# Per-phase division of B products, decays, skip term and u, and half the out projection plus z by VectorE, in a bidirectional selective-scan block

### What does this kernel compute?

```python
def _mamba(x, in_proj, conv_w, conv_b, x_proj, dt_w, dt_b, A_log, Dv, out_proj):
    xz = einsum('bld,ed->ble', x, in_proj); xi, z = split(xz, 2)
    xc = silu(depthwise_conv4(xi, conv_w) + conv_b)              # D_INNER = 256
    dt, Bm, Cm = split(einsum('ble,fe->blf', xc, x_proj), [8, 24])   # 16 states
    delta = softplus(einsum('blr,er->ble', dt, dt_w) + dt_b)
    A = -exp(A_log)
    def step(h, (xt, dt_, bt, ct)):
        h = exp(dt_[..., None] * A) * h + dt_[..., None] * bt[:, None, :] * xt[..., None]
        return h, einsum('bdn,bn->bd', h, ct)
    y = scan(step) + xc * Dv
    return einsum('ble,de->bld', y * silu(z), out_proj)

h = tokens(x)                                  # (64, 250, 128)
q = layernorm(h)
f, b = _mamba(q, forward), flip(_mamba(flip(q), backward))
h = h + layernorm((f + b) * 0.5 + q) * ln_g + ln_b
out = h + layernorm(h)
```

### Which lines change?

- Which pairs of states go by w tiles, on which engine and at which steps, now depends on the phase: the first (W_ACT0, W_POOL0), odd, even, and the last (W_ACT7, with no w on GpSimd). In all there are 264 w tiles on ScalarE (256 before), 64 on GpSimd (64) and 46 B products on VectorE (48). No w tiles are made ahead of the first phase any more.
- The decays run ahead by 1 to 5 units, by a table for each kind of phase, where it was 2 throughout.
- For the first three chunks VectorE makes `0.5 * out projection + z` in one pass over PSUM (`sum_z`, two instructions); before, ScalarE halved (two instructions) and GpSimd added z (one).
- VectorE makes the second half of u for phases 1, 4 and 6, in GpSimd's place.
- In phases 1 and 3 VectorE adds the skip term into PSUM (two instructions a phase) in place of a matmul with a diagonal matrix (two a phase).
- The dt projection contracts over 41 rows (32 of them zero weights) in place of 9.
- Most of the side work stands at other steps. `MERGED`, `AFFINE_BY_DVE` and `LAST_C` are off or empty.

```diff
-DA_AHEAD = 2
+DA_STEPS0 = (2, 1, 4, 3, 3, 2, 2, 5, 4, 3, 3, 2, 1, 2, 2, 2)
+DA_STEPS1 = (3, 2, 3, 2, 2, 1, 2, 4, 4, 3, 3, 2, 1, 2, 3, 3)
+DA_STEPS2 = (2, 1, 3, 2, 2, 1, 2, 5, 4, 4, 4, 3, 2, 2, 2, 2)
+DA_STEPS7 = (2, 1, 3, 2, 2, 1, 2, 5, 4, 3, 3, 3, 2, 3, 2, 2)
 LAG = 4
-SILU_FILL = 2
+MERGED_FILL = 2
+SILU_FILL = 14
+LAST_WARM = 0
 WARM_BEFORE, WARM_BETWEEN, WARM_TURN, WARM_SPLIT, WARM_FILL = 22, 13, 4, 3, 4
 
-C_ON_DVE = (TOTAL - 2, TOTAL - 1)
+LAST_C = ()
+C_ON_DVE = tuple(n for n in range(TOTAL - UNITS, TOTAL) if n % UNITS in LAST_C or n >= TOTAL - 2)
+MERGED = False
+SKIP_BY_DVE = (1, 3)
...
-CONV = ((place(0, 0), place(0, 2), place(1, 1), place(1, 1)), (place(1, 1), place(1, 1), place(1, 1), place(1, 1)))
-CONV1 = ((place(0, 0), place(1, 1), place(2, 1), place(3, 1)), (place(0, 2), place(1, 2), place(2, 2), place(3, 2)))
-LATE, LATE_SILU, LATE_U = 2, 0, 0
-GATE, XPROJ, BT, DT = (place(1, 2), place(2, 1)), place(3, 1), place(4, 2), (place(6, 0), place(5, 1))
-Y, UT = (place(8, 0), place(10, 2)), (place(13, 1), place(12, 0))
-TURN, TURN1, TOKENS, TOKENS1 = (0, place(13, 0)), (0, place(14, 2)), (1, place(15, 1)), place(9, 1)
-TAIL = ((0, place(14, 1)), (0, place(15, 1)))
+CONV = ((place(0, 2), place(0, 2), place(1, 0), place(1, 1)), (place(1, 2), place(1, 2), place(1, 2), place(1, 2)))
+CONV1 = ((place(0, 0), place(2, 1), place(3, 2), place(4, 0)), (place(0, 1), place(2, 2), place(3, 2), place(3, 2)))
+LATE, LATE_SILU, LATE_U = 2, 1, 0
+GATE, XPROJ, BT, DT = (place(2, 1), place(2, 1)), place(3, 1), place(4, 2), (place(6, 1), place(6, 2))
+Y, UT = (place(8, 0), place(8, 1)), (place(13, 1), place(10, 2))
+TURN, TURN1, TOKENS, TOKENS1 = (0, place(14, 0)), (0, place(14, 2)), (1, place(12, 1)), place(10, 1)
+TAIL = ((0, place(15, 0)), (1, place(0, 0)))
 LAST_SKIP, LAST_OUT = 12, 14
 
-FETCH, FETCH2, TOKENS1_COPY = (1, 13), 14, 9
-
-YT, SILU, XPROJ_COPY, BT_COPY, SOFTPLUS, UT_COPY = (4, 5), 3, 4, 5, 6, (12, 11)
-TURN_COPY, NORM_Z, OUT_HALF = (0, 11), (0, 8), ((0, 15), (1, 0))
-TURN1_COPY, NORM_Z1 = (0, 14), (0, 12)
-TOKENS_COPY, NORM_Q, NORM_OUT = (1, 15), (1, 4), (1, 10)
-
-GATED0, GATED1 = 9, 11
-STATS_Z1, STATS_Z, STATS_Q, STATS_OUT = (0, 11), (0, 3), (1, 1), (1, 9)
-
-PARTS, U0, U1 = 4, 7, 9
-ROOT_Z1, ROOT_Z, ROOT_Q, ROOT_OUT = (0, 11), (0, 6), (1, 3), (1, 9)
-SHIFT_Z1, SHIFT_Z, SHIFT_Q, SHIFT_OUT = (0, 10), (0, 6), (1, 2), (1, 8)
-ADD_Z, RESIDUAL, STORE = (1, 0), (1, 4), (1, 14)
-
-
-
-
-W_ACT = {2: [(-2, 4), (-1, 4)], 4: [(3, 5), (5, 3)], 6: [(6, 6), (8, 2)], 7: [(7, 2), (9, 3), (10, 3)]}
-
-BETWEEN = ('stats_out',)
-W_POOL = {5: [(2, 1), (3, 5), (6, 2)]}
-TURNED = sorted([*W_ACT, *W_POOL])
+FETCH, FETCH2, TOKENS1_COPY = (1, 15), 13, 9
+
+YT, SILU, XPROJ_COPY, BT_COPY, SOFTPLUS, UT_COPY = (4, 5), 3, 4, 5, 6, (13, 11)
+TURN_COPY, NORM_Z, OUT_HALF = (0, 15), (0, 12), ((0, 15), (1, 1))
+TURN1_COPY, NORM_Z1 = (0, 15), (0, 14)
+TOKENS_COPY, NORM_Q, NORM_OUT = (1, 12), (1, 4), (1, 14)
+
+GATED0, GATED1 = 8, 9
+STATS_Z1, STATS_Z, STATS_Q, STATS_OUT = (0, 11), (0, 5), (1, 1), (1, 11)
+
+PARTS, U0, U1 = 5, 8, 9
+ROOT_Z1, ROOT_Z, ROOT_Q, ROOT_OUT = (0, 12), (0, 7), (1, 2), (1, 12)
+SHIFT_Z1, SHIFT_Z, SHIFT_Q, SHIFT_OUT = (0, 11), (0, 11), (1, 1), (1, 13)
+ADD_Z, RESIDUAL, STORE = (1, 0), (1, 8), (1, 15)
+
+
+
+
+W_ACT0 = {4: [(1, 8)], 6: [(5, 3), (7, 5)], 7: [(8, 2), (9, 2), (10, 4)]}
+W_ACT1 = {3: [(-2, 2), (-1, 2), (1, 4)], 4: [(3, 2), (4, 3), (5, 3)], 6: [(5, 3), (7, 5)], 7: [(7, 2), (9, 3), (10, 3)]}
+W_ACT2 = {3: [(-2, 2), (-1, 2), (0, 4)], 4: [(3, 2), (4, 3), (5, 3)], 6: [(5, 8)], 7: [(7, 2), (8, 3), (9, 1), (10, 2)]}
+W_ACT7 = {2: [(-2, 4), (-1, 4)], 3: [(0, 4), (1, 4)], 4: [(2, 4), (3, 4)], 5: [(4, 4), (5, 4)], 6: [(6, 3), (7, 5)], 7: [(8, 4), (9, 4)]}
+
+BETWEEN = ('gated', 'stats_out')
+W_POOL0 = {2: [(0, 8)], 5: [(3, 8)]}
+W_POOL1 = {5: [(1, 8)]}
+W_POOL2 = {5: [(1, 8)]}
+W_POOL7 = {}
+SUM_BY_DVE, AFFINE_BY_DVE, SUM_STEP, CENTRE_STEP, AFFINE_STEP, BIAS_STEP = (0, 1, 2), (), (1, 0), (1, 2), (1, 4), (1, 0)
+U_BY_DVE, U_STEP = (1, 4, 6), 10
+
+
+def by_phase(first, odd, even, last):
+
+    return [first] + [odd if m % 2 else even for m in range(1, PHASES - 1)] + [last]
+
+
+W_ACT = by_phase(W_ACT0, W_ACT1, W_ACT2, W_ACT7)
+DA_STEPS = by_phase(DA_STEPS0, DA_STEPS1, DA_STEPS2, DA_STEPS7)
+W_POOL = by_phase(W_POOL0, W_POOL1, W_POOL2, W_POOL7)
+TURNED = [(m, r) for m in range(PHASES) for r in sorted([*W_ACT[m], *W_POOL[m]])]
 
 
 def w_made(m, r):
 
-    same = W_POOL if r in W_POOL else W_ACT
-    return m * len(same) + len([v for v in same if v <= r])
+    same = W_POOL if r in W_POOL[m] else W_ACT
+    return len([v for v in TURNED if v <= (m, r) and v[1] in same[v[0]]])
+
+
+def chunks_with_factors(n, c):
+
+    return len([q for q in range(c) if not (n == 1 and q in AFFINE_BY_DVE)])
+
+
+def decays_upto(n):
+
+    return min(n + DA_STEPS[n // UNITS][n % UNITS], TOTAL - 1) if n >= 0 else DA_STEPS[0][0] - 1
...
-                pe.matmul(m[:, 0:TC], dtw[DT0:XR + 1, p % 2, db * 128:(db + 1) * 128], dbl[p % 2][DT0:XR + 1, :],
+                pe.matmul(m[:, 0:TC], dtw[64:XR + 1, p % 2, db * 128:(db + 1) * 128], dbl[p % 2][64:XR + 1, :],
...
-                m = m_ps[bank_of("y", p, db)]
+                skipped = p not in SKIP_BY_DVE
+                m = m_ps[bank_of("y", p, db)] if skipped else bank("y", p, db)
                 pe.wait_ge(yt_ready, 2 * p + db + 1)
                 for j in range(NT):
-                    mm = turned(m[:, j * TP:(j + 1) * TP], yts[db][:, j * 128:(j + 1) * 128], TP, first=False,
-                                last=j == NT - 1)
+                    mm = turned(m[:, j * TP:(j + 1) * TP], yts[db][:, j * 128:(j + 1) * 128], TP,
+                                first=not skipped and j == 0, last=j == NT - 1)
                 mm.then_inc(job_filled, 1)
...
-                if r in TURNED:
-                    if r in W_POOL:
+                if (p, r) in TURNED:
+                    if r in W_POOL[p]:
...
-            for n in range(DA_AHEAD):
+            for n in range(decays_upto(-1) + 1):
...
-                    if n + DA_AHEAD < TOTAL:
-                        decay(n + DA_AHEAD)
+                    for da_n in range(decays_upto(n - 1) + 1, decays_upto(n) + 1):
+                        decay(da_n)
...
-                    if i > 0 and (d, k) == OUT_HALF[0]:
+                    if i > 0 and (d, k) == OUT_HALF[0] and i - 1 not in SUM_BY_DVE:
                         out_half(i - 1, 0)
-                    if i > 0 and (d, k) == OUT_HALF[1]:
+                    if i > 0 and (d, k) == OUT_HALF[1] and i - 1 not in SUM_BY_DVE:
                         out_half(i - 1, 1)
...
-                    if front and k == U1 + late_u(m):
+                    if front and k == U1 + late_u(m) and m + 1 not in U_BY_DVE:
                         make_u(m + 1, 1)
                     if i > 0:
-                        if (d, k) == ADD_Z:
+                        if (d, k) == ADD_Z and i - 1 not in SUM_BY_DVE:
                             add_z(i - 1)
...
+            dve.memset(dtw[64:DT0], 0.0).then_inc(setup_ones, 1)
...
+            def sum_z(c):
+
+                if c > 0:
+                    dve.wait_ge(out_ready, c)
+                for part in range(2):
+                    dve.wait_ge(job_filled, filled_at("tail", c, part))
+                    rows = slice(2 * part, 2 * part + 2)
+                    m = m_ps[bank_of("tail", c, part)][0:TP, 0:2 * DM].rearrange("p (j n) -> p j n", j=2)
+                    dve.scalar_tensor_tensor(s[:, rows, :], m, 0.5, z[c % 3][:, rows, :], ALU.mult,
+                                             ALU.add).then_inc(drained[bank_of("tail", c, part)], 1)
...
+                if p in SKIP_BY_DVE:
+                    dve.scalar_tensor_tensor(y, xc[p % 3][:, db, :], dskip[:, d, db:db + 1], y, ALU.mult,
+                                             ALU.add).then_inc(skipped_in, 1)
+                    dve.wait_ge(skipped_in, 2 * SKIP_BY_DVE.index(p) + db + 1)
...
+                if m + 1 in U_BY_DVE and due("u", U_STEP):
+                    make_u(m + 1, 1)
...
+                if i > 0 and i - 1 in SUM_BY_DVE and due("sum_z", *SUM_STEP):
+                    sum_z(i - 1)
```

More of the change, by code:

```diff
@@ L111, in w_ops @@
     found = []
-    for r in sorted(W_ACT):
-        for phase, at in ((m, k), (m + 1, k - UNITS)):
+    for phase, at in ((m, k), (m + 1, k - UNITS)):
+        for r in sorted(W_ACT[phase]) if phase < PHASES else ():
             done = 0
-            for step, count in W_ACT[r]:
-                if step == at and phase < PHASES:
+            for step, count in W_ACT[phase][r]:
+                if step == at:
                     found += [(phase, r, n) for n in range(done, done + count)]
@@ L124, in w_before @@
     found = []
-    for r in sorted(W_ACT):
+    for r in sorted(W_ACT[0]):
         done = 0
-        for step, count in W_ACT[r]:
+        for step, count in W_ACT[0][r]:
             if step < 0:
@@ L134, in w_index @@
 def w_index(m, r):
```

(67 more changed lines are left out.)

65 lines of the change are left out of this document (42 added, 23 removed).

### Where does the old version spend its time?

How to read it: one execution, slowest core, us unless ns; L and a number is a source line. 1 busy time by engine, 2 the same in 40 slices (tenths; PEclk the granted TensorE clock), 3 DMA queues, 4 the chain that set the end, 5 groups by cost and what they waited for, 6 DMA issues and landing times.

```text
span 434.9 us, 7094 instructions; the slowest of 8 cores (431.7 to 434.9 us)
## 1 busy us (share of the span) xinstructions
PE 392.5 (90%) x2436; PEld 294.8 (68%) x2436; DVE 375.7 (86%) x335; ACT 375.2 (86%) x721; POOL 371.5 (85%) x271
## 2 busy tenths in 40 slices
PE   8989799999999999999799999999789999479980
PEld 3434568656885699767685679677665789368880
DVE  2769837978998989989898999988998999898974
ACT  1589987999999999999999999999999999892811
POOL 0047857999998999889999999999999999999940
PEclk9998959999999979999999999999999999887996
DMA  7443404542347233511333313411346244342300
GB/s 191 102 138 56 92 4 98 124 102 68 79 97 166 58 83 105 102 48 49 97 98 118 93 61 113 115 49 54 93 112 126 72 97 96 95 92 52 116 4 24
DMA packets 14226, 38.46 MB, mean 88 GB/s; under 512 B 1528, under 2 KB 5606, under 8 KB 14191
## 3 DMA queue, kind: packets, MB, share of 16 engines
q1 hardware_dynamic: 13936, 37.88, 35.5%
q10 hardware_dynamic: 255, 0.13, 0.1%
HBM read 36.72 MB, written 1.28 MB: 87 GB/s over the span
## 4 chain that ended last, share of the span: by engine, by line
PE 37%; POOL 24%; issue 15%; ACT 13%; DVE 9%; POOLq 0%; DVEq 0%; ACTq 0%
POOL hc L1201 18%; PE y_ps L525 10%; PE g_ps L525 8%; DVE hc L1322 5%; ACT da L1025 5%; PE m_ps L582 4%; ACT w L969 3%; POOL w L1190 2%; PE y_ps L531 2%; PE m_ps L616 2%; PE m_ps L600 2%; ACT L1011 2%; POOL u L1174 1%; PE m_ps L608 1%; PE m_ps L639 1%
## 5 line engine op out<-in xcount | busy, mean ns | idle before, releaser
L1322 DVE TENSOR_TENSOR_SCAN hc<-da,g_ps 128x1000 f32<-128x1000 f32 x126 | 277.0, 2226 | 25.5 <-PE g_ps L525 14.3
L1201 POOL TENSOR_TENSOR hc<-hc,c_all 128x1000 f32<-128x1000 f32 x126 | 289.2, 2320 | 9.6 <-DVE hc L1322 9.3
L1025 ACT ACTIVATE da<-delta,a_neg 128x498 f32<-128x498 f32 x256 | 163.3, 700 | 0.0
L525 PEld LDWEIGHTS y_ps<-ident,hc 128*125 128x125 f32 x1024 | 129.7, 194 | 18.9 <-issue 13.5
L525 PE MATMUL y_ps<-ident,hc 128*125 128x128 f32 x1024 | 138.2, 280 | 0.0
L969 ACT ACTIVATE w<-ut,bt 125x256 f32<-125x256 f32 x256 | 110.7, 497 | 0.3
L525 PE MATMUL g_ps<-ident,w 125*128 125x125 f32 x640 | 88.2, 283 | 15.7 <-DVE hc L1322 14.8
L525 PEld LDWEIGHTS g_ps<-ident,w 125*128 125x128 f32 x640 | 74.0, 147 | 23.5 <-DVE hc L1322 20.8
L1308 DVE TENSOR_TENSOR g_ps<-u,g_ps 128x1000 f32<-128x1000 f32 x48 | 57.1, 1189 | 10.3 <-PE g_ps L733 10.1
L582 PE MATMUL m_ps<-zt,convw 128*128 128x500 f32 x120 | 55.7, 598 | 0.0
L582 PEld LDWEIGHTS m_ps<-zt,convw 128*128 128x128 f32 x120 | 22.3, 194 | 20.4 <-issue 19.3
(11 more groups left out here) (98 smaller groups left out, 328.2 us busy)
## 6 DMA issues: line engine op xcount, KB each, us to landing
c_all<-c_rows SPq DMA_DIRECT2D x64, 500.0 KB, 4.7
xin<-x_t SPq DMA_DIRECT2D x3, 375.0 KB, 6.6
c_all<-conv_w SPq DMA_DIRECT2D x2, 512.0 KB, 7.7
out<-out_sb SPq DMA_DIRECT2D x3, 250.0 KB
xin<-x_t SPq DMA_DIRECT2D x2, 187.5 KB, 5.0
hc<-in_w SPq DMA_DIRECT2D x2, 128.0 KB, 4.4
inw<-in_w SPq DMA_DIRECT2D x2, 128.0 KB
outw<-out_w SPq DMA_DIRECT2D x1, 256.0 KB
```

The costliest lines, as they stand in the source:

```text
L525: return pe.matmul(dst, src, ident[0:rows, 0:rows], start=first, stop=last, is_transpose=True, skip_group_check=True)
L1025: op = act.activation(states(da[n % RING])[j].rearrange("p (s t) -> p s t", s=SC)[:, :, 1:T], steps, ACT.Exp, scale=a_neg[:, p % 2, db, 2 ...
L1201: pool.tensor_tensor(hc, hc, c_all[:, pair % CRING].rearrange("p n t -> p (n t)"), ALU.mult).then_inc(hc_ready, 1)
L1322: dve.tensor_tensor_scan(dst, da[n % RING][:], across(g_ps[n % 2]), 0.0, ALU.mult, ALU.add).then_inc(scanned, 1)
```

### How fast was the old version?

| | |
|---|---|
| time, median of 3 runs | 437.34 us (437.06 to 437.46) |
| time of the profiled execution | 437.14 us |
| its span, slowest core (all cores) | 434.9 us (431.7 to 434.9) |
| granted TensorE clock, slowest core | 0.949 |
| TensorE matmul / load busy | 392.5 / 294.8 us |
| VectorE busy | 375.7 us |
| ScalarE busy | 375.2 us |
| GpSimd busy | 371.5 us |

### Faster or slower?

About level: a run takes 0.46% less time than it did.

The time fell from 437.13 to 435.41 us (medians of 20 executions each). The ratio is 0.9954, 95% interval 0.9939 to 0.997; that is about 2.0 us. One execution of the changed kernel took 468.87 us, with one die at a lower granted clock, and most executions of the experiments were some 10 to 20 us longer in the same way; no comparison of times rests on these. The profiled execution of the changed kernel took 432.0 us, the shortest of its 20, with spans of 427.7 to 429.8 us.

What follows compares the result with a forecast made beforehand. GpSimd was taken to bound 220 to 375 us, and waits with no engine full 35 to 97 us. Gains of 3 + 0.5 + 2.5 + 1.5 = 7.5 us gave 430.0 us, range 425.5 to 435.5.

Steps and rivals of the forecast that it cites:

- That GpSimd sets the pace in the middle: From 220 to 375 us: GpSimd, busy 154.2 of 155 us, bounds the kernel; relieving it by 5.0 us gains about 3.
- the stretch before it: From 97 to 220 us: GpSimd loses 2.5 us of work, ScalarE 0.7, VectorE gains about 5; counted gain 0.5 us.
- the 5 us: From 220 to 375 us: GpSimd sheds two additions of z (1.27 us each) and two second u (1.25 each), 5.0 us.
- That u costs VectorE some 0.8 us: From 220 to 375 us: two u moved to VectorE, estimated by their columns at 0.8 us each.
- That the eight w tiles leaving ScalarE at the head give 2.5 us: At the head: eight w tiles move from ScalarE to a little-used GpSimd, gaining about 2.5 of 3.3 us.
- That the last phase gives 1.5 us: Last phase: GpSimd makes no w tiles, VectorE two B products fewer, no next phase to prepare; gain about 1.5 us.
- The strongest way to the other side: From 97 to 220 us: VectorE's side work and ScalarE's bunches cost over 1 us in eight phases; about 439 us; slower 0.09.

### Why the forecast had the right direction and the wrong size

The forecast was 430.0 us, 7.5 us less than before, in a range of 425.5 to 435.5; the time fell by 2.0 us, to 435.41, at the very edge of the range (ratio 0.9954, 0.9939 to 0.997). The direction was right in part by luck: the forecast had most of the gain in the middle of the kernel, where the change lost, and the two ends gained twice what it had for them. A phase is one pass over a chunk in one direction; a core makes eight, 0 to 7, of 41 to 54 us. In each of its 16 units VectorE scans and GpSimd then makes the C product of the scan. The claims, one by one:

1. **That GpSimd sets the pace in the middle, so that taking 5 us from it leaves 3 us of gain, and 3.5 with the stretch before it. Wrong in sign, and the costliest step.** GpSimd was relieved, but phases 1 to 6 went from 284.3 to 289.5 us at full clock. GpSimd was busy for 154.2 of 155 us, but VectorE, which hands it every scan, waited only 6.4 us in the same stretch, and never for GpSimd directly. With one thing moved in the kernel before, the second half of the product u (delta times xc) from GpSimd to VectorE in phases 3 and 5, both went from 49.2 to 51.0 us. In phase 3 VectorE worked 1.9 us more, its waits stayed at 3.0 us, and GpSimd merely ran less far behind the scans at the end of the phase (3.3 us for 6.0). So VectorE's work and its waits for TensorE and ScalarE made the length of the phase, and GpSimd's relief bought nothing. In the changed kernel the same two phases took 51.0 us as well, with VectorE at 48.2 us of work for 45.3 and at 1.9 us of waits for 3.1. The count behind the 5 us was off too: of the two u counted from 220 to 375 us one lies before it, at 216 us, which makes it 3.8.

2. **That u costs VectorE some 0.8 us, by its columns. Mis-sized: it took 1.86 us in phase 0 and 2.35 and 2.37 us in phases 3 and 5.** Each began while GpSimd's C product was running and ended 0.54 us after that product's end, and in phase 3 GpSimd's following C product took 2.72 us from start to start in place of 2.25. How long u takes goes by what is left of GpSimd's instruction: the first u of the kernel began 0.64 us into a GpSimd instruction of 1.01 us and took 0.90 us, and with GpSimd at rest, on one core of the kernel before with u moved, it took 0.66. So the 0.8 us were near enough for VectorE alone, and the term left out was the wait for GpSimd. VectorE's product reads two tensors in SBUF. Its passes for the sum and the skip term read one tensor in PSUM and one in SBUF and took 0.41 and 0.72 us beside GpSimd's products, no more than passes of about the same size at the two ends of the kernel, where GpSimd stands still (0.42 and 0.74 us). The Trainium skill, "SBUF — State Buffer", section "Who interferes with whom", states this as a rule: a VectorE instruction with two SBUF inputs and a GpSimd instruction that reads SBUF exclude each other for the whole instruction, and whoever issues second waits. By that rule the trace agrees, with 2.35 us for the u that began 0.48 us into a C product against 0.66 for one with no GpSimd instruction beside it. The Trainium skill's "Perfetto Trace Analysis", section "GPSIMD Engine Instruction", advises to time GpSimd by the spacing of starts, which is how 2.25 and 2.72 were taken.

3. **What VectorE's new work and the new order cost together.** With u given back to GpSimd in the changed kernel phase 5 fell from 51.0 to 50.2 us; with the sum `0.5 * out projection + z` given back to ScalarE and GpSimd phases 3 and 5 fell from 51.0 to 50.6 and phase 7 from 41.5 to 41.0. The one pass over PSUM is thus a small loss, 1.3 us over the three chunks. With all of VectorE's new work undone (u, sum and skip term) phases 1 to 6 still took 288.2 us, 1.3 less than after the change and 3.9 more than before it. That is no clean split. Where u went back to GpSimd, TensorE stood still for it for 2.7 to 2.8 us in phases 3 and 5 (0.7 before) and VectorE then waited 1.4 us that the changed kernel does not have; so up to 2.8 of the 3.9 us belong to the undoing. What is left comes with the new order as a whole (the dt projection over 41 rows stayed in too, but its matmuls take as long as over 9, 0.58 and 0.68 us): from there, putting back the old shares of w tiles gave 294.6 us, the old decays 289.0 and the old steps of the side work 297.9 (the first and the last with clock drops in them). Which tables cost it together stays open.

4. **That the eight w tiles leaving ScalarE at the head give 2.5 us. Right in kind, at half the size.** Phase 0 fell from 54.0 to 48.7 us, and with the eight tiles alone given back to ScalarE it took 53.4 to 53.7. They were priced at their own 3.3 us. But with ScalarE late TensorE also paused 4.0 us for the silu and then made the gates at half clock (3.4 us of it), so that VectorE waited 5.8 us and not 2.3 at unit 6. The first scan starts at the same time in both kernels (28.7 us), and the delay shows six units later.

5. **That the last phase gives 1.5 us. At half the size too.** It fell from 44.6 to 41.5 us; with the odd phases' shares of w tiles put back it took 44.1 to 44.4. VectorE's two B products of 1.19 us, fewer by the new shares, would make 2.4 us of that; that they count in full is argued from the sizes and was not measured by itself.

6. **What had no term: the time is that of the slowest of eight cores.** Core 7 went from 432.4 to 428.1 us, which with the 2.2 us outside the span would be about 430. But every execution's slowest core decides. In the 19 executions of the changed kernel that the ratio is taken from, 60 of 152 core spans were under 429 us and 33 were 432 or more, at mean granted clocks of 0.975 and 0.964, and the median of the slowest was 433.2. The slowest core of the profiled execution before was at 434.9. So 4.3 us gained by a core were 2.0 us in the time. How much a drop can cost a core was seen directly: 10.2 us at half clock made the same phase 50.2 us and not 46.7.

The sum, then: +5.2 in the middle (forecast -3.5), -5.3 at the head (-2.5), -3.1 in the last phase (-1.5), together -3.2 us on clean phases, -4.3 on a whole core (the old kernel had one more short drop in it), and -2.0 in the time. **The main cause of the small gain is that VectorE and not GpSimd set the length of the middle phases that were to gain:** the second half of u, moved to VectorE alone in the kernel before, made phases 3 and 5 1.8 us longer each (49.2 to 51.0), as much as the whole change did, and these 3.6 us are most of the 5.2 that ate into the 8.4 us gained at the two ends. The other 1.6 us, nearly all in phases 1, 4 and 6, are not explained; in phase 4 (46.8 to 47.7 us) it isn't VectorE's new work, as it took 47.8 us without it.

The strongest way to the other side, that VectorE's side work between scans and ScalarE's bunches of w tiles cost over 1 us in each of the eight phases and the kernel takes 439 us, had named the right place in VectorE, but charged it to all phases and left out what the ends gained.

### What carries over to other kernels?

When one engine is busy all the time, look at what its neighbour in the loop waits for before moving work to it: if that is only a few per cent, and none of it for the busy engine, the neighbour already sets the time, and the work moved to it is added to the time. Price an elementwise product of two SBUF tensors moved to VectorE from a row where GpSimd runs beside it, and give VectorE the passes that read PSUM and at most one SBUF tensor. Undoing one part inside a new schedule can bring in a wait of its own, so look for new waits before calling the rest of the loss the schedule's. Schedules of several tables are to be judged whole: here each old table put back alone made the kernel slower or left it the same, while the head and the tail were gains by themselves.

### What did the runs show of the hardware?

- A product of two SBUF tensors on VectorE (128x500) took 0.66 us with no instruction of GpSimd beside it and up to 2.40 us beside one, by how much of GpSimd's was left when it began: it always ended 0.53 to 0.55 us after that instruction. GpSimd's C product that began beside its end took 2.73 to 2.79 us in place of 2.3.
- The granted clock dropped to half for 3.4, 6.8, 10.2, 13.7 or 17.1 us at a time, at places that differed between cores with the same program. What that cost differed: 6.8 and 10.2 us of it in phase 2 cost 2.7 and 3.5 us with the sum given back, but in phase 2 of the kernel before 3.4 us cost nothing (46.8 us with and without) and 6.8 us 1.1. The changed kernel lost the 13.7 us drop that seven of the eight cores of the old one had from 52 to 54 us on; on core 7 it began at 51.8 us, in a pause of TensorE of 2.6 us.
- In one run the granted clock was 0.81 for 161 us in all eight cores at once, while TensorE was busy for 50.3 of 51 us in phase 2; phases 1 to 3 then took 53.7, 51.4 and 55.4 us. With the old steps of the side work it was 0.81 for 4 to 15 us on every core. What caused it is open.
- The dt projection took as long over 41 rows as over 9: at full clock on core 7 the first and the second matmul of each pair took 683 and 579 ns over 41 rows, 682 and 577 over 9.
